# Two stages of a one-core kernel: causal heads as straight code, token shift by transfers

**Trace summary.** How to read it: one execution, slowest core, us unless ns; L and a number is a source line. 1 busy time by engine, 2 the same in 40 slices (tenths; PEclk the granted TensorE clock), 3 DMA queues, 4 the chain that set the end, 5 groups by cost and what they waited for, 6 DMA issues and landing times. The chain is left out here.

```text
span 2750.7 us, 65055 instructions
## 1 busy us (share of the span) xinstructions
PE 2465.0 (90%) x21482; PEld 1531.5 (56%) x21568; DVE 2117.6 (77%) x5973; ACT 1765.6 (64%) x4218; POOL 1452.8 (53%) x1491
## 2 busy tenths in 40 slices
PE   5699999998998999999989656899999989599897
PEld 2377777776665777777756433454444444354453
DVE  7788888886768888888867665887777777289887
ACT  7788788875436788788844355365555556466664
POOL 6777777774217777777722443233333333355654
PEclk8899999999999999999999877899999999799998
DMA  4111111111001111111100033222222221000000
GB/s 121 25 33 33 33 33 33 31 31 38 1 1 37 33 33 33 33 33 31 33 7 1 1 98 116 62 68 62 61 59 64 57 67 36 2 8 13 16 13 16
DMA packets 64880, 103.61 MB, mean 38 GB/s; under 512 B 15508, under 2 KB 41168, under 8 KB 59856
## 3 DMA queue, kind: packets, MB, share of 16 engines
q1 hardware_dynamic: 63552, 99.55, 13.9%
q10 hardware_dynamic: 1040, 0.52, 0.1%
HBM read 48.40 MB, written 16.78 MB: 24 GB/s over the span
## 5 line engine op out<-in xcount | busy, mean ns | idle before, releaser
L1462 DVE TENSOR_REDUCE maxima<-scores_a 128x1 f32<-128x512 f32 (+3 forms) x1024 | 429.7, 482 | 100.4 <-PE scores_a L1362 67.1
L528 POOL TENSOR_TENSOR rnorm<-sumsq,mhalf 128x16 f32<-128x16 f32 x128 | 372.6, 2911 | 133.6 <-DVE sumsq L771 133.4
L1442 ACT ACTIVATE probs_t<-scores_b 128x1024 f32<-128x1024 f32 x256 | 261.4, 1021 | 262.0 <-PE scores_b L1409 262.0
L1344 POOL TENSOR_SCALAR_AFFINE_SELECT probs_t<-probs_t 128x384 f32<-128x384 f32 (+1 forms) x512 | 195.8, 406 | 433.0 <-ACT probs_t L1444 433.0
L540 POOL TENSOR_TENSOR rot_a<-rot_a,rot_b 128x512 f32<-128x512 f32 x128 | 210.9, 1648 | 147.9 <-DVE rot_b L745 147.9
L1360 PE MATMUL scores_a<-k_stack,q_stack 96*128 96x512 bf16 (+3 forms) x1024 | 246.0, 311 | 32.9 <-DVE maxima L1462 25.6
L536 POOL TENSOR_TENSOR rot_a<-rot_a,rot_b 128x512 f32<-128x512 f32 x128 | 216.7, 1693 | 0.0
L1362 PE MATMUL scores_a<-mk 128*128 128x128 bf16 x1024 | 200.0, 225 | 0.0
L1409 PE MATMUL scores_b<-q_stack,k_stack 128*128 128x256 bf16 (+3 forms) x938 | 164.3, 294 | 29.3 <-ACT probs_t L1444 10.1
L1375 PE MATMUL o_t_quad<-probs_t,values_quad 128*32 128x512 f32 (+3 forms) x2048 | 183.9, 455 | 4.0 <-POOL probs_t L1344 4.0
L667 PEld LDWEIGHTS o_ps<-v,probs_t 128*64 128x64 f32 x2048 | 128.9, 137 | 93.3 <-issue 92.8
(11 more groups left out here) (213 smaller groups left out, 6957.5 us busy)
## 6 DMA issues: line engine op xcount, KB each, us to landing
vx<-v SPq DMA_DIRECT2D x256, 130.0 KB, 2.4
q_stack<-qk_split SPq DMA_DIRECT2D x96, 192.0 KB
k_stack<-qk_split SPq DMA_DIRECT2D x96, 192.0 KB
qk_split<-qk_parts SPq DMA_DIRECT2D x16, 768.0 KB, 3.7
out_dram<-out SPq DMA_DIRECT2D x16, 256.0 KB, 2.3
wq<-in_L_ffn_wqkv SPq DMA_DIRECT2D x2, 768.0 KB, 5.0
q_stack<-neg_max_parts SPq DMA_DIRECT2D x96, 8.0 KB, 2.3
w_routed<-in_L_ffn_Wr SPq DMA_DIRECT2D x1, 1024.0 KB, 5.3
```

Of the source, the lines that this page charges most:

```text
L528: pool.tensor_tensor(rn[:, :], ss[:, :], mhalf[:, :], ALU.pow).then_inc(q["rn"].sem, 1)
L1344: pool.affine_select(diag, diag, [[0, n_], [1, P]], ALU.is_ge, 0.0, base=0, channel_multiplier=-1).then_inc(cut.sem, 1)
L1442: act.activation(PT[u][c][:, 0:1024], B[:, 0:1024], ACT.Exp).then_inc(ex.sem, 1)
L1462: last = dve.tensor_reduce(MX[g][:, hh % GH, i:i + 1], A[:, OFF[i]:OFF[i] + (i + 1) * P], AX, ALU.max)
```

**Starting point.**

| what | value |
|---|---|
| median of three runs | 2758.01 us |
| profiled execution, its own time | 2752.46 us |
| span of its profile | 2750.7 us |
| PE busy | 2465.0 us (90%) |
| DVE busy | 2117.6 us (77%) |
| ACT busy | 1765.6 us (64%) |
| POOL busy | 1452.8 us (53%) |
| granted TensorE clock, mean | 0.95 |
| PE lines from 700 to 765 us (L899, L905, L888, L872, L878, L880), summed | 77.3 us |
| VectorE's waits put down to "issue" at L1462, from 1750 to 2240 us | 22.9 us in 5, longest 4.9 us |
| TensorE's waits at L1360 for the maxima of L1462, same stretch | 17.4 us in 7, longest 3.7 us |
| starts of the long exponential (L1442) of five heads that follow each other | 1890.99, 1892.81, 1895.79, 1898.01, 1900.23 us |
| busy sum and mean of the reductions L1462 | 429.7 us, 482 ns, four a head |
| transfers of vx, and of the maxima's parts, issue to landing | 2.4 and 2.3 us |

**Task.**

```python
x = x + norm(conv(norm(x)))
x = x + norm(local(norm(x)))      # DEPTH = 2 layers, 8 heads of 64, window 64
x = x + norm(causal(norm(x)))     # 16 heads of 8 features, causal softmax
x = x + norm(experts(norm(x)))

# each layer of local():
x = x + window_attention(shift_token(x)) @ wo
h = shift_token(x)                # features 64:128 taken from the token before, zeros for token 0
h = layernorm(h) * lg + lb
a, g = split(h @ w1 + b1)         # 2 x 341 inner features
x = x + (a * gelu(g)) @ w2 + b2

# causal():
q, k, v = split(x @ w_attn + b_attn)
p = softmax(where(causal, q @ k.T / sqrt(8), -inf))
x = p @ v                         # the projection follows in the next stage
```

**Patch.** It has two parts. In the feed-forward the shifted half of S comes by two transfers a batch into one of two SBUF tiles, SHB, issued when the LayerNorm of two batches earlier is done; for the first two batches of a layer they are issued inside the attention stage. The two matmuls and their PSUM tile go, and so does the load of their matrices. VectorE and ScalarE read SHB in place of the PSUM tile. The output product runs chunk by chunk over all four tiles, each chunk behind its own third of z. In the causal stage the loops of all engines are written out, with waits on constants, and the extra semaphore increments (`settle`) go. The pieces of a quad move: piece 0 and piece 1 stay at heads 1 and 2 of the next quad, pieces 2 and 3 move from its head 3 to head 0 of the quad after it, and the turn moves from head 1 to head 3. VectorE's store of a quad moves with it, and the transposition of the maxima comes one head later.

```diff
@@ -208,6 +207,14 @@
                                      row[:, (1 - h) * half:(2 - h) * half].to_broadcast([P, half]))\
                           .then_inc(sems_a["w_in"].sem, 16)
 
+            def shift_batch(sp, b, u):
+
+                half = D // 2
+                sp.dma_start(SHB[u][1:P, :, :], S[0:P - 1, bass.ds(b * TB, TB), half:D])\
+                  .then_inc(sems_f["shd"][u].sem, 16)
+                sp.dma_start(SHB[u][0:1, 1:TB, :], S[P - 1:P, bass.ds(b * TB, TB - 1), half:D])\
+                  .then_inc(sems_f["shd"][u].sem, 16)
+
             def load_ffn(sp, L):
                 def load(dst, src):
                     sp.dma_start(dst, src).then_inc(sems_f["w_in"].sem, 16)
...
@@ -380,6 +384,8 @@
                     dve.memset(v[:, :, :], 1.0)
                 dve.memset(KEYS[:, :, :, :], 0.0)
                 dve.memset(HT[:, 0:1], 0.0)
+                for a in SHB:
+                    dve.memset(a[0:1, 0, :], 0.0)
 
                 for s in SLOTS:
                     a, b, c = items(s)
@@ -516,6 +522,10 @@
                     after(sp, q["pv"], i - TB)
                     for lo, src in ((0, VN[t]), (WIN, VN[(t - 1) % TB])):
                         sp.dma_start(VX[t][lo:lo + WIN, :, :], src[lo:lo + WIN, :, :]).then_inc(q["vx"][t].sem, 16)
+                    if n == NT - 8:
+                        for bb in range(2):
+                            after(sp, q["xadd"], L * NT + bb * TB + TB - 1)
+                            env["shift_batch"](sp, bb, bb)
 
             @block.gpsimd
             def _(pool):
...
@@ -803,14 +813,15 @@
 
 
 def ffn_sems(steps, Norm, ctx):
-    per = dict(w_in=1, sh=1, hb=2, tp=1, ht=1, g=3, a=3, ge=3, z=3, w2=1, xb=1, upd=1)
+    per = dict(w_in=1, hb=2, tp=1, ht=1, g=3, a=3, ge=3, z=3, w2=1, xb=1, upd=1)
     made = {k: steps("ffn_" + k, v) for k, v in per.items()}
     made["ln"] = Norm("ffn_ln", ctx, 2, on_act=True)
...
@@ -835,6 +845,11 @@
         with nc.Block() as block:
             @block.sync
             def _(sp):
+                def slot(b, u, has):
+                    if has(0) and has(2):
+                        sp.wait_ge(q["hb"].sem, q["hb"].at(base + b - 2))
+                        env["shift_batch"](sp, b, u)
+                run(sp, slot)
                 if L + 1 < env["DEPTH"]:
                     env["load_attention"](sp, L + 1)
                     sp.wait_ge(env["sems_a"]["w_in"].sem, (L + 2) * (16 * 8))
@@ -871,22 +886,14 @@
                         for t in range(TB):
                             last = pe.transpose(TP[:, t * P:(t + 1) * P], HB[:, t, :], ident[:, :])
                         last.then_inc(q["tp"].sem, 1)
-                    if has(0):
-
-                        if has(1):
-                            pe.wait_ge(q["hb"].sem, q["hb"].at(n - 1))
-                        pe.matmul(SH[:, :, :], shiftm[:, 0, :], S[:, b * TB:(b + 1) * TB, HALF:D],
-                                  start=True, stop=False, skip_group_check=True)
-                        pe.matmul(SH[:, 1:TB, :], shiftm[:, 1, :], S[:, b * TB:(b + 1) * TB - 1, HALF:D],
-                                  start=False, stop=True, skip_group_check=True).then_inc(q["sh"].sem, 1)
                     if has(2):
-                        pe.wait_ge(q["z"].sem, q["z"].at(n - 2))
                         if has(3):
                             pe.wait_ge(q["upd"].sem, q["upd"].at(n - 3))
-                        for t in range(TB):
-                            for c, m in enumerate(CH):
+                        for c, m in enumerate(CH):
+                            pe.wait_ge(q["z"].sem, q["z"].at(n - 2, c + 1))
+                            for t in range(TB):
                                 last = pe.matmul(OB[:, t, :], Z[u][c][0:m, t * P:(t + 1) * P], w2t[0:m, c, :],
-                                                 start=(c == 0), stop=(c == NCH - 1), skip_group_check=True)
+                                                 start=(c == 0 and t == 0), stop=(c == NCH - 1), skip_group_check=True)
                         last.then_inc(q["w2"].sem, 1)
                     if has(1):
                         pe.wait_ge(q["ht"].sem, q["ht"].at(n - 1))
@@ -915,7 +922,7 @@
 
                         if has(1):
                             act.wait_ge(q["tp"].sem, q["tp"].at(n - 1))
-                        ln.apply_act(act, n, lambda t: [HB[:, t, HALF:D]], lambda t: [SH[:, t, :]])\
+                        ln.apply_act(act, n, lambda t: [HB[:, t, HALF:D]], lambda t: [SHB[u][:, t, :]])\
                           .then_inc(q["hb"].sem, 1)
                     if has(0) and not has(1):
                         shifted_half()
...
@@ -944,9 +951,9 @@
 
                 def slot(b, u, has):
                     n = base + b
-                    pieces = lambda t: [S[:, b * TB + t, 0:HALF], SH[:, t, :]]
+                    pieces = lambda t: [S[:, b * TB + t, 0:HALF], SHB[u][:, t, :]]
                     if has(0):
-                        dve.wait_ge(q["sh"].sem, q["sh"].at(n))
+                        dve.wait_ge(q["shd"][u].sem, (n - u) * 16 + 32)
                         ln.stats(dve, n, pieces)
                     if has(2):
                         dve.wait_ge(q["w2"].sem, q["w2"].at(n - 2))
@@ -1231,7 +1238,7 @@
         CW = P // QH
         OFF = [0, 1 * 512, 1 * P, 2 * 512]
         OFT = [0, 512, 1024, 512 + 3 * P]
-        PIECES = [[], [0], [1], [2, 3]]
+        PIECES = [[2, 3], [0], [1], []]
         with ExitStack() as ctx:
             MX = [sb(f"maxima{g}", [P, GH, TB], ctx=ctx) for g in range(2)]
             NM = sb("neg_max", [GH * TB, P], ctx=ctx)
...
@@ -1257,9 +1264,9 @@
             def quad(b, hh, k=0):
 
                 b, c = back(b, hh // QH, k, H2 // QH)
-                return S[:, bass.ds(b * TB, TB), QH * D2 * c:QH * D2 * (c + 1)].rearrange("p i (h d) -> p i h d", d=D2)
-
-            def run(eng, first, second, last=None, late=3):
+                return S[:, b * TB:(b + 1) * TB, QH * D2 * c:QH * D2 * (c + 1)].rearrange("p i (h d) -> p i h d", d=D2)
+
+            def run(eng, first, second, last=None, late=4):
 
 
 
@@ -1274,16 +1281,8 @@
                             last(b - 1, 1 - ub, 1)
                         if last and hh == GH + late and do1:
                             last(b, ub, 0)
-                heads(0, 0, True, False)
-                heads(1, 1, True, True)
-                with eng.Fori(1, NB // 2) as bp:
-                    for ub in range(2):
-                        heads(bp * 2 + ub, ub, True, True)
-                heads(NB, 0, False, True)
-
-            def at_least(n, low):
-
-                return not isinstance(n, int) or n >= low
+                for b in range(NB + 1):
+                    heads(b, b % 2, b < NB, b > 0)
 
             with nc.Block() as block:
                 @block.sync
@@ -1291,7 +1290,6 @@
                     def maxima(b, ub, g):
 
                         sp.wait_ge(mp.sem, mp.at(b * 2 + g))
-                        settle(sp, ready)
                         for c in range(3):
                             sp.dma_start(QS[ub][MAXR + c:MAXR + c + 1, g * GH:(g + 1) * GH, :]
                                          .rearrange("p h s -> p (h s)"), MP[g][:, c, :]).then_inc(mdma[g].sem, 16)
...
@@ -1299,21 +1297,16 @@
                     def load(b, ub, g):
 
                         sp.wait_ge(sc2.sem, sc2.at((b - 2) * H2 + (g + 1) * GH - 1))
-                        settle(sp, ready)
                         load_stacks(sp, b, ub, g)
                     for g in range(2):
                         load_stacks(sp, 1, 1, g)
                     maxima(0, 0, 0)
-                    with sp.Fori(0, NB // 2 - 1) as j:
-                        for k in range(2):
-                            b, ub = j * 2 + 1 + k, 1 - k
-                            maxima(b - 1, 1 - ub, 1)
-                            load(b + 1, 1 - ub, 0)
-                            maxima(b, ub, 0)
-                            load(b + 1, 1 - ub, 1)
-                    maxima(NB - 2, 0, 1)
-                    for g in range(2):
-                        maxima(NB - 1, 1, g)
+                    for b in range(1, NB):
+                        for g in range(2):
+                            maxima(b - 1 + g, (b - 1 + g) % 2, 1 - g)
+                            if b + 1 < NB:
+                                load(b + 1, (b + 1) % 2, g)
+                    maxima(NB - 1, (NB - 1) % 2, 1)
 
                 @block.gpsimd
                 def _(pool):
@@ -1330,14 +1323,12 @@
 
                         if hh % QH == 0:
                             n = b * (H2 // QH) + hh // QH
-                            if at_least(n, 2):
+                            if n >= 2:
                                 pool.wait_ge(pv.sem, pv.at(n - 2))
-                                settle(pool, ready)
                             pool.tensor_copy(VS[(hh // QH) % 2][:, :, :, 0:D2], quad(b, hh))\
```

(59 more changed lines are left out.)

**Forecast.** The prediction took TensorE as the limit in both places, the feed-forward and the causal heads. Its terms, 26 + 36 + 8 = 70 us, led from 2758 to 2688 us, range 2662 to 2715 us.

**Outcome.** Change in run time: -3.6%.

The changed kernel took 2656.14 us, median of four runs (2654.52 to 2661.25), against 2754.94 us for the kernel before in runs beside it. The ratio is 0.9644, 95% interval 0.9622 to 0.9666: about 98 us less. 2656 us lies 6 us under the predicted range of 2662 to 2715 us, and the gain is 98.8 us where 70 us was forecast.

A forecast was written before the change was run, and what follows sets the result against it.

The forecast's parts named there:

- The feed-forward: Feed-forward: dropping the token shift's two matmuls saves 0.9 us a batch, 29 us for 32 batches; 26 us taken.
- The transfers stayed hidden: Feed-forward: transfers replacing the matmuls, issued about 8 us ahead and landing in 2 to 4 us, should stay hidden.
- The order of pieces: Causal heads: spreading the quad pieces evens TensorE's heads, 3.0 us against 1.8 us; gives only some 8 us.
- TensorE is near full: Causal heads: the reason given why evening TensorE's heads would give only some 8 us.
- VectorE's 1.7 us of reductions: Causal heads: said to set the pace of the 1.8 us head without a piece or the turn.
- The loop's edges: Causal heads: the loop is paid at its edges, and heads written out lose those gaps; 36 us taken.
- seven thin stretches of 36 us: Causal heads: stretches with an edge hold 52 to 56 reductions, not 64; about 70 lacking, 17 heads, 39 us.
- The rival: Causal heads: straight code can't be fetched beside 60 GB/s of stack loads; 90 us more, about 2778 us; slower 0.02.

**Why the prediction was too cautious.**

The change made the kernel 98.8 us faster, from 2754.9 to 2656.1 us. Three causes carry it, each measured alone: 37 us come from the new order of the quad's pieces and its turn, 36.6 us from code fetches at the turns of the causal loop that are gone, and 27 us from the feed-forward. They add up to 101 us, which agrees with 98.8 us within the few us by which the sets of runs differ. The prediction had 8, 36 and 26 us.

**The feed-forward: right.** The prediction scaled the busy time of the two matmuls that shift the tokens to the length of the stretch that they lie in, got 29 us and took 26 us. With the old feed-forward put back the kernel took 2683.5 us, 27 us more. A batch went from 9.03 to 8.27 us, while TensorE showed 60 of 60 us busy in both. The transfers stayed hidden, as forecast, but with little to spare: the prediction expected them to land in 2 to 4 us, and issuing the two of a batch alone took 7.3 us of a batch's 8.27 us. How the 27 us divide between the transfers and the order of the output product was not tried.

**The order of pieces: the term that was mis-sized, 8 us for a measured 37.** The prediction saw that the heads of a quad are uneven: 3.0 us for the one with piece 0 and the turn, 1.8 us for the one with nothing. It then gave the even spread only 8 us, because "TensorE is near full". That step failed. With the heads written out but pieces and turn at their old places the kernel took 2693.1 us, 37 us more. The busy share hid the gain: for the work of two quads TensorE showed 17.63 us busy of 18.40 before and 17.03 of 17.40 after, so only 0.4 of the 1.0 us won had been shown as idle time, and 0.6 us had been counted as busy. The size was to be had from the heads themselves. The turn costs the head with piece 0 some 0.4 us and costs an empty head next to nothing: with the turn moved back alone, the four heads took 2.28, 2.91, 2.22 and 1.72 us, and with it in the empty head that head took 1.77 us and the one with piece 0 took 2.43 to 2.54 us. Over 64 quads 0.4 to 0.5 us is 26 to 32 us; the kernel with the turn moved back measured 2685.1 us, 29 us more than the changed one. The other 8 us are the pieces' own move. Between the first and the last transposition of the maxima it gives 3.7 us (568.0 against 564.3 us); what makes up the rest was not tried.

The prediction also said that VectorE's 1.7 us of reductions set the pace of the empty head. TensorE's recorded wait there is another: in the kernel before it waits 0.45 us for ScalarE's short exponential at 1901.54 us. VectorE reduces without a pause meanwhile, so both are near 1.7 us a head, and which one limits stays open. The turn fits into that head either way.

**The loop's edges: right in size, wrong in cause.** The prediction charged 36 us to the turns of the loop, and they did go: six of them had cost 34.7 us. (It counted seven thin stretches of 36 us; the sixth edge falls into two of them.) But it took them for what any loop costs. That the term came out right is partly luck, for the same loops with VectorE's code a few places further on have next to nothing to lose. With the loops of all engines kept and only the order and feed-forward changed, the kernel took 2660.1 us against 2656.1 us, and an edge cost 0.4 us. With 40 one-column memsets added to VectorE at the start of the kernel before, and its loops and order untouched, the edges vanished: 2716.9 against 2753.5 us. With VectorE's loop code put back to its old place, two instructions earlier, in the kernel with loops and the new order, they returned at some 8 us each: 2709.5 against 2660.1 us.

In both kernels with dear edges some five packets of instructions fall on each turn of the loop and VectorE waits up to 7.2 us for "issue"; in those without, there are none in the loop. At the first edge of the kernel before VectorE's branch is recorded at 1855.9 us, packets start at 1857.0, 1859.8 and 1862.8 us, and VectorE's next reduction starts at 1861.85 us. The profile doesn't say which engine a packet is for; that these are VectorE's follows from the edits, for the 40 memsets moved VectorE's code alone. So what the change removed is a branch back whose target had to be fetched again, because of where VectorE's loop body stood in its code. Two more memsets on VectorE, which the change needed for another purpose, removed it in the new order as well as writing the heads out did. That writing out brings nothing else within the heads is shown by the kernel written out in the old order: its 8 heads took 18.4 us, just as in the loop.

Not all of an edge is the wait itself. TensorE was busy for 2.56 of 6 us around the first edge, and in the 6 us behind it its granted clock was 0.50 (1.2 GHz) in place of 1.00. In the heads the clock stood at 0.50 for 27 us in the kernel before, for 41 us in the one with VectorE's code put back, and never, from 1780 to 2240 us, in those without fetches in the loop or without the loop.

The Trainium skill, page "Runtime: NRT & Kernel Launch", section "Instruction fetch mechanics", says that most engines hold two blocks of 16 KiB (256 instructions each) of code, and that "a taken branch whose target isn't in the current 2-page window forces a DMA fetch of the target page before execution can continue". The runs agree with the second: the wait and the packets come behind the branch. VectorE's loop body has 294 recorded instructions, from one branch to the next. By the page's figure that is more than one block and less than two, so that it lies in two or in three of them by its place alone; that is an estimate. How much is held can't be told from a run here, and q14's packets are of 8 KB (0.20 MB in 25), not 16.

**The rival: didn't occur.** The slower end was to come from straight code that can't be fetched beside the stack loads. The written-out heads ran at 17.4 us for 8 from the second transposition of the maxima to the last but one, with 69 to 74 GB/s of transfers beside them from 1786 to 2110 us.

**What to carry to other kernels.**

Where several engines take turns at setting the pace, list the time of each step of the period and put the movable work into the step in which the fullest engine waits for another; the busy share of TensorE can read 96% and still hide the gain. Before a loop is blamed or written out for its edges, look for instruction packets inside it and for "issue" waits after the branch: if they come each turn, shift that engine's code by some dozens of cheap instructions and measure again. And when a change touches an engine's instruction count ahead of a loop, even by two, the loop's speed may change with it.

**What was not expected of the hardware.**

Forty useless one-column memsets made a kernel 36.6 us faster, and two memsets taken from VectorE made another 49.4 us slower. A loop edge of a body of 294 VectorE instructions cost 0.0 to 0.5 us when no code was fetched, 4.9 to 7.6 us with fetches in the old order (above the 18.4 us of 8 heads) and 8.0 to 8.9 us with fetches in the new one (above the 17.4 us of 8 heads). Behind each dear edge TensorE's granted clock stood at 0.50 for a while, so the stall on VectorE's side also left TensorE slower for some us. And a transfer of 0.8 KB kept its issuing queue for 6.5 us.
